# Graph attention and cross attention on 8 cores: attention vector spread from 128 rows, one more warm-up product, loads reordered, the targets' affine step moved from VectorE to GpSimd

### What does this kernel compute?

```python
def layernorm(x, eps=1e-5):                       # x: 2048 x 256
    return (x - mean(x)) / sqrt(var(x) + eps)

h = relu(layernorm(x))                            # layer 0: graph attention, 2048 nodes
h0 = h @ W
e = leaky_relu(s1[:, None] + s2[None, :], 0.2)    # s1 = h0 @ a[:256], s2 = h0 @ a[256:]
e = where(adj > 0, e, -9e15)                      # adj: 2048 x 2048 int32
x = x + elu(softmax(e, axis=1) @ h0)

hs = relu(layernorm(x))                           # layer 1: cross attention, 8 heads of 32
hs = where(node, ln1(hs), 0)
ht = where(node, ln1(h_target), 0)                # ln1: layer norm with a scale and a bias
q, k, v = (ht @ Wq + bq) / sqrt(32), hs @ Wk + bk, hs @ Wv + bv
ctx = softmax(where(adj, q k^T, -1e30)) @ v       # per head
ht = where(node, ln2(ht + where(node, ctx @ Wo + bo, 0)), 0)
return x + ht + gelu(ht @ W1) @ W2
```

### Which lines change?

The attention vector is loaded into the first row of a 128-row tile that VectorE has zeroed, and the product that spreads it runs over 128 rows and no longer over one. The dummy products after the first turnings are two instead of one. Among the loads the attention vector comes after the second group of x, the node mask before the targets, and the first adjacency tile before the key and value weights. The targets are normalised, scaled and shifted by GpSimd: it makes bias times mask first (`target_shift`), then normalises and scales, then adds. GpSimd's short work on the key and value weights (`lift`) comes behind this and no longer ahead of it.

```diff
--- before.py
+++ after.py
@@ -106,7 +106,7 @@
         node_i, node = sb("node_i", [P, NT], I32), sb("node", [P, NT])
         targets, own_x = sb("targets", [P, TT, D]), sb("own_x", [P, TT, D])
         stats, mv, rstd = sb("stats", [P, NT, 6]), sb("mv", [P, NT, 2]), sb("rstd", [P, NT])
-        less_mean, att_row = sb("less_mean", [P, XG]), sb("att_row", [1, 2 * D])
+        less_mean, att_rows = sb("less_mean", [P, XG]), sb("att_rows", [P, 2 * D])
         tstats, tmv, trstd = sb("tstats", [P, TT, 6]), sb("tmv", [P, TT, 2]), sb("trstd", [P, TT])
         least = sb("least", [P, 2 * QUAD, QUAD])
         recip = sb("recip", [P, TT, HEADS])
@@ -183,8 +183,8 @@
         w0_in, att_in, target_in, node_in, key_value_in, query_in, late_in, ffn_in, stored = sems(
             "w0_in att_in target_in node_in key_value_in query_in late_in ffn_in stored")
 
-        ident_zeroed, ident_made, ones_made, node_made, bq_scaled, lift_made, own_masked = sems(
-            "ident_zeroed ident_made ones_made node_made bq_scaled lift_made own_masked")
+        ident_zeroed, att_zeroed, ident_made, ones_made, node_made, bq_scaled, lift_made, own_masked = sems(
+            "ident_zeroed att_zeroed ident_made ones_made node_made bq_scaled lift_made own_masked")
 
         A_att, A_weights, A_stats, A_aggr, A_var, A_root, A_shift, A_first_normed, A_normed, A_turned, A_hT, A_proj, A_high, A_low, A_scores, A_spread, A_row = sems(
             "A_att A_weights A_stats A_aggr A_var A_root A_shift A_first_normed A_normed A_turned A_hT A_proj A_high A_low A_scores A_spread A_row")
@@ -194,8 +194,8 @@
         E_sum, E_inv, E_straight, E_bent, E_step, E_root, E_normed, E_turned, E_rows_a, E_rows_b, E_k, E_key, E_v, E_value = sems(
             "E_sum E_inv E_straight E_bent E_step E_root E_normed E_turned E_rows_a E_rows_b E_k E_key E_v E_value")
 
-        Q_stats, Q_var, Q_root, Q_normed, Q_affine, Q_turned, Q_copied, Q_proj, Q_whole = sems(
-            "Q_stats Q_var Q_root Q_normed Q_affine Q_turned Q_copied Q_proj Q_whole")
+        Q_stats, Q_var, Q_root, Q_shift, Q_normed, Q_affine, Q_turned, Q_copied, Q_proj, Q_whole = sems(
+            "Q_stats Q_var Q_root Q_shift Q_normed Q_affine Q_turned Q_copied Q_proj Q_whole")
 
         W_spread, W_lifted, W_high, W_low, weight_parts_made = sems("W_spread W_lifted W_high W_low weight_parts_made")
 
@@ -307,17 +307,18 @@
                 sp.dma_start(x_in_rows[:, first:end, :], x[:, first:end, :]).then_inc(x_in[g], 16)
 
             load_group(0)
-            sp.dma_start(att_row[:], attn0.rearrange("n o -> o n")).then_inc(att_in, 16)
             load_group(1)
+            sp.wait_ge(att_zeroed, 1)
+            sp.dma_start(att_rows[0:1, :], attn0.rearrange("n o -> o n")).then_inc(att_in, 16)
             sp.dma_start(w0[:, :, 0:D], W0).then_inc(w0_in, 16)
             for g in range(2, len(X_GROUPS)):
                 load_group(g)
+            sp.dma_start(node_i[:], node_cols).then_inc(node_in, 16)
             sp.dma_start(target_rows[:], h_target).then_inc(target_in, 16)
             sp.dma_start(affine_rows[:], ln1_rows.broadcast_to([P, 2, D])).then_inc(target_in, 16)
+            load_adj(0)
+            sp.dma_start(affine_cols[:], ln1_cols).then_inc(key_value_in, 16)
             sp.dma_start(key_value[:], Wkv).then_inc(key_value_in, 16)
-            sp.dma_start(affine_cols[:], ln1_cols).then_inc(key_value_in, 16)
-            load_adj(0)
-            sp.dma_start(node_i[:], node_cols).then_inc(node_in, 16)
             sp.dma_start(wq[:], Wq).then_inc(query_in, 16)
             load_adj(1)
             load_adj(2)
@@ -368,6 +369,22 @@
                 pool.wait_ge(node_made, 1)
                 pool.wait_ge(Q_root, 1)
                 pool.tensor_tensor(trstd[:], trstd[:], node[:, 0:TT], ALU.mult).then_inc(Q_root, 1)
+                pool.wait_ge(Q_root, 2)
+                for t in range(TT):
+                    pool.tensor_scalar(target_rows[:, t, :], target_rows[:, t, :], tmv[:, t, 0:1], trstd[:, t:t + 1], ALU.subtract, ALU.mult).then_inc(Q_normed, 1)
+                pool.wait_ge(Q_normed, TT)
+                pool.tensor_tensor(target_rows[:], target_rows[:], ln1s.rearrange("p (o d) -> p o d", o=1).broadcast_to([P, TT, D]), ALU.mult).then_inc(Q_affine, 1)
+                pool.wait_ge(Q_shift, TT)
+                pool.wait_ge(Q_affine, 1)
+                pool.tensor_tensor(targets[:], targets[:], target_rows[:], ALU.add).then_inc(Q_affine, 1)
+
+            def target_shift():
+
+                pool.wait_ge(node_made, 1)
+                pool.wait_ge(target_in, 32)
+                for t in range(TT):
+                    pool.tensor_scalar(targets[:, t, :], ln1b, node[:, t:t + 1], None, ALU.mult).then_inc(Q_shift, 1)
+
 
             def lift():
 
@@ -377,8 +394,9 @@
                 pool.wait_ge(lift_made, 1)
                 pool.tensor_scalar(lift_col[:], lift_col[:], 1.0 / D, None, ALU.mult).then_inc(lift_made, 1)
 
+            target_shift()
+            queries()
             lift()
-            queries()
 
             for t in range(NT):
                 pool.wait_ge(E_step, (t + 1) * POST)
@@ -434,7 +452,7 @@
 
                 pe.wait_ge(att_in, 16)
                 pe.wait_ge(ones_made, 1)
-                pe.matmul(pa[:, 1, :], minus_half[0:1, 0:1].broadcast_to([1, P]), att_row[:], start=True, stop=True).then_inc(A_att, 1)
+                pe.matmul(pa[:, 1, :], minus_half[:, 0:1].broadcast_to([P, P]), att_rows[:], start=True, stop=True).then_inc(A_att, 1)
 
             def turn_pair(p):
                 for t in (2 * p, 2 * p + 1):
@@ -479,7 +497,7 @@
                 last.then_inc(W_spread, 1)
 
             def turn_targets():
-                pe.wait_ge(Q_affine, 3)
+                pe.wait_ge(Q_affine, 2)
                 for c in range(KC):
                     for t in range(TT):
                         last = turn(pt[:, 1, c * ROWS + t * P:c * ROWS + (t + 1) * P], targets[:, t, c * P:(c + 1) * P])
@@ -645,7 +663,7 @@
             keep_warm(pa[:, 0, 0:D], 3)
             turn_pair(0)
             turn_pair(1)
-            keep_warm(pa[:, 0, 0:D], 1)
+            keep_warm(pa[:, 0, 0:D], 2)
             project_pair(0)
             project_pair(1)
             turn_group(1)
@@ -1210,18 +1228,6 @@
                 dve.wait_ge(Q_stats, 2 * TT)
                 dve.tensor_scalar(tmv[:, :, 1:2], tmv[:, :, 1:2], EPS, None, ALU.add).then_inc(Q_var, 1)
 
-            def target_affine():
-                dve.wait_ge(Q_normed, TT)
-                dve.tensor_tensor(target_rows[:], target_rows[:], ln1s.rearrange("p (o d) -> p o d", o=1).broadcast_to([P, TT, D]), ALU.mult).then_inc(Q_affine, 1)
-                dve.wait_ge(Q_affine, 1)
-                for t in range(TT):
-                    dve.scalar_tensor_tensor(out=targets[:, t, :], in0=ln1b, scalar=node[:, t:t + 1], in1=target_rows[:, t, :], op0=ALU.mult, op1=ALU.add).then_inc(Q_affine, 1)
-
-            def target_normed():
-                dve.wait_ge(Q_root, 2)
-                for t in range(TT):
-                    dve.tensor_scalar(target_rows[:, t, :], target_rows[:, t, :], tmv[:, t, 0:1], trstd[:, t:t + 1], ALU.subtract, ALU.mult).then_inc(Q_normed, 1)
-
             def mask_and_least(n, heads=range(QUAD)):
                 if step(n):
                     q, r = divmod(n, CH)
@@ -1298,6 +1304,7 @@
                 dve.wait_ge(D_ff, t + 1)
                 dve.tensor_tensor(final[:, t, :], own_x[:, t, :], pa[:, t, 0:D], ALU.add).then_inc(D_out, 1)
 
+            dve.memset(att_rows[:], 0.0).then_inc(att_zeroed, 1)
             x_rows(0)
             x_stats(0)
             x_rows(1)
@@ -1318,8 +1325,6 @@
             low_pair(3)
             target_stats()
             low_pair(4)
-            target_normed()
-            target_affine()
             low_pair(5)
             mask_edges(0)
             mask_first_scores(0)
```

### What does the profiler show before the change?

One profiled execution on the slowest core, in us unless ns is written; L12 is line 12 of the kernel. 1 busy time (PEld: TensorE's weight loads), 2 busy tenths in 40 slices (PEclk: granted clock), 3 DMA queues, 4 the chain that ended last, 5 costly groups with the idle time before them and its releaser, 6 DMA issues.

```text
span 288.4 us, 6463 instructions; the slowest of 8 cores (285.5 to 288.4 us)
## 1 busy us (share of the span) xinstructions
PE 270.5 (94%) x2418; PEld 235.2 (82%) x2418; DVE 242.4 (84%) x538; ACT 217.4 (75%) x390; POOL 71.9 (25%) x109
## 2 busy tenths in 40 slices
PE   7789778999999999999999999999799999999886
PEld 5578668889999999999999999866466665778676
DVE  3796999999989989899898966888899999969332
ACT  3445499998988898899888996334989899897441
POOL 3122000421333213321233023132089920002020
PEclk9999999999999999999999999999999999999999
DMA  6999565481431544224422000000700000000001
GB/s 136 233 240 334 204 235 186 144 315 38 148 112 72 166 153 141 88 115 168 146 77 107 0 2 2 0 1 2 273 22 2 1 2 2 2 1 3 2 0 39
DMA packets 7649, 28.22 MB, mean 98 GB/s; under 512 B 1089, under 2 KB 3649, under 8 KB 5058
## 3 DMA queue, kind: packets, MB, share of 16 engines
q1 hardware_dynamic: 7618, 27.80, 29.7%
HBM read 27.54 MB, written 0.26 MB: 96 GB/s over the span
## 4 chain that ended last, share of the span: by engine, by line
PE 67%; DVE 12%; DMA 6%; ACT 5%; issue 5%; SPq 3%; POOL 2%; DVEq 0%; POOLq 0%
PE pa L526 27%; PE pq L430 8%; PE pq L617 7%; PE pt L430 6%; DMA node_i<-in_node_cols 6%; PE pa L634 4%; PE pt L558 4%; PE pt L572 3%; ACT ring L1001 3%; PE pa L751 2%; DVE ring L1235 2%; PE pa L430 2%; DVE edge_mask L1117 2%; DVE edge L1139 2%; PE pq L731 1%
## 5 line engine op out<-in xcount | busy, mean ns | idle before, releaser
L526 PE MATMUL pa<-proj_a,weight_a 128*128 128x256 f32 x256 | 74.9, 293 | 1.0 <-DVE weight_b L1146 0.8
L526 PE MATMUL pa<-proj_a,weight_b 128*128 128x256 f32 x256 | 72.4, 283 | 0.0
L526 PE MATMUL pa<-proj_b,weight_a 128*128 128x256 f32 x256 | 72.3, 283 | 0.0
L526 PEld LDWEIGHTS pa<-proj_a,weight_a 128*128 128x128 f32 x256 | 48.7, 190 | 3.4 <-issue 3.2
L526 PEld LDWEIGHTS pa<-proj_b,weight_a 128*128 128x128 f32 x256 | 48.8, 191 | 0.0
L526 PEld LDWEIGHTS pa<-proj_a,weight_b 128*128 128x128 f32 x256 | 48.7, 190 | 0.0
L1001 ACT ACTIVATE ring<-ring,least 128x512 f32<-128x512 f32 x64 | 45.7, 718 | 1.4 <-DVE least L1235 1.4
L1146 DVE TENSOR_TENSOR weight_b<-pq,weight_a 128x1024 fp32r<-128x1024 f32 x32 | 39.1, 1223 | 6.0 <-ACT weight_a L859 5.7
L385 POOL TENSOR_TENSOR brstd<-own_var,minus_half 128x1 f32<-128x1 f32 x16 | 8.8, 549 | 126.1 <-DVE own_var L1177 126.1
L430 PE MATMUL pq<-ident,edge 128*128 128x128 f32 x256 | 33.4, 273 | 2.5 <-ACT edge L880 1.5
L1235 DVE CUSTOM_DVE_ANT_0 ring<-pq,mask,least 128x512 f32<-128x512 f32 x48 | 33.2, 747 | 2.2 <-PE pq L617 1.7
(11 more groups left out here) (183 smaller groups left out, 528.2 us busy)
## 6 DMA issues: line engine op xcount, KB each, us to landing
adj_in<-in_adj SPq DMA_DIRECT2D x18, 1024.0 KB, 5.2
x_tile<-in_x SPq DMA_DIRECT2D x16, 128.0 KB, 2.6
w<-in_W SPq DMA_DIRECT2D x2, 1024.0 KB, 7.1
x_in_rows<-in_x SPq DMA_DIRECT2D x3, 512.0 KB, 9.1
x_in_rows<-in_x SPq DMA_DIRECT2D x2, 256.0 KB, 3.0
key_value<-in_Wkv SPq DMA_DIRECT2D x1, 512.0 KB, 12.6
last_rows<-in_late_rows SPq DMA_DIRECT2D x1, 512.0 KB, 6.0
w<-in_W SPq DMA_DIRECT2D x1, 256.0 KB, 5.6
```

What stands on the lines that cost most here:

```text
L526: last = pe.matmul(pa[:, t % 2, 0:D], weights[:, h, k * P:(k + 1) * P], rows[:, j, :], start=(j == 0 and i == 0), stop=(j == NT - 1 and i ...
```

### How fast was the old version?

| | |
|---|---|
| time, median of 3 runs | 289.53 us (289.45 to 290.14) |
| the profiled execution's own time | 290.26 us |
| span of its slowest core (core 6) | 288.4 us |
| spans of cores 0 to 7 | 285.6, 287.4, 286.5, 286.2, 286.6, 286.9, 288.4, 285.5 us |
| busy on core 6 | PE 94%, DVE 84%, PEld 82%, ACT 75%, POOL 25% |
| PE busy on core 6, 20 to 38 us | 15.64 of 18.00 us |
| PE busy on core 6, 60 to 180 us | 119.31 of 120.00 us |

### What did the forecast say?

Bound by a TensorE, ScalarE and VectorE chain in the first 38 us, by TensorE from 60 us. Slowest core gains about 1.0 us, taken as 0.8 us, other terms nothing: 288.7 us, range 287.9 to 289.8.

### Did it help?

The edit cost 1.0% of the run time.

| | before | after |
|---|---|---|
| time, median of 4 runs each | 289.83 us (289.45 to 290.16) | 293.05 us (292.24 to 293.44) |
| ratio after to before | | 1.0101 (95% interval 1.0078 to 1.0124) |
| spans of cores 0 to 7, profiled execution | 285.6 to 288.4 us | 291.7, 287.3, 288.8, 290.2, 288.6, 290.5, 289.2, 289.7 us |

The change makes the kernel 1.0% slower. The first thing to read is the view of the cores: the span, and the mean clock that was granted to TensorE.

The account below looks back on a forecast made before the run.

Parts of the forecast that it names:

- VectorE's wait for the late mask, and TensorE's 1.57 us behind it, go whole.: Core 6, before the last pair: mask loaded earlier and work off VectorE remove 1.57 us; span 288.4 to about 286.9 us.
- The prediction saw that on core 1: Core 1, last pair: the same wait is 0.59 us, TensorE already the limit, nearly nothing won; span stays near 287.4 us.
- 0.8 us of the 1.0 us: Slowest core gains about 1.0 us in the profiled execution; 0.8 us taken, as the late mask may be rarer elsewhere.
- The GpSimd chain: Targets' step on GpSimd after 25.8 us: ends near 33.2 us, 1 us too late for queries, giving 290.5 us; slower 0.13.
- the spread over 128 rows may run at the full clock: Product spreading the attention vector, 2.07 us over one row on core 1: counted nothing, since x's third group sets the next turnings.
- counting nothing for the second dummy and the spread over 128 rows: Opening: second dummy costs some 0.3 to 0.45 us in a place with slack; the spread's possible full clock counts nothing.

### Why was the prediction wrong?

The prediction was 288.7 us, faster by about 0.8 us; measured were 293.05 us against 289.83 us. The direction was wrong. The main cause of the slowdown is the move of the targets' step (normalise, scale, shift) from VectorE to GpSimd: with that move alone taken back, and the spread over 128 rows, the second dummy and the new order of loads left as changed, the kernel took 290.17 us against 290.11 us of before. Most of the loss comes from GpSimd's three small operations for the lift, which now stand behind the targets: moved ahead of them, they bring the ratio to before down from 1.0101 to 1.0029.

**"VectorE's wait for the late mask, and TensorE's 1.57 us behind it, go whole."** They did go: no core waited ahead of its last pair. But the gain never reached the time, and this is the step of the sum that failed. With the targets' step on VectorE and the loads reordered those waits were gone too, yet the ratio to before was 0.9993, and the mean span of all cores fell only from 286.9 to 286.6 us. The late mask was a matter of one core of eight in one execution; on the others TensorE was already running the pairs almost without a gap. The prediction saw that on core 1, and still took 0.8 us of the 1.0 us.

**The GpSimd chain was given only as the strongest way to the other side, ending 1 us too late at a time of 290.5 us.** GpSimd's work did make the kernel slower, but not by the wait that was named. The two normalisations, the product and the addition took 3.46, 1.45 and 1.26 us where 2.4, 2.4, 1.3 and 1.3 us had been set down, so the chain was even shorter than feared and ended at 31.6 us on core 1, before the 32.2 us that the prediction took as the limit. But TensorE was there at 30.4 us and waited 1.28 us. That wait cost nothing that was resolved: a kernel whose TensorE didn't wait for the targets had a ratio of 1.0034, against 1.0029 with the wait, and stood idle 1.13 us for the first scores instead. The prediction put at nothing what the diff places behind the chain, the three tiny operations for the lift, of which TensorE needs the last: another 0.90 us. Moving those three ahead of the chain, and nothing else, took the ratio from 1.0101 to 1.0029.

**Not in the prediction: the clock.** It said that the spread over 128 rows may run at the full clock, and counted nothing for the clock anywhere. Around the two waits TensorE's granted clock fell to 0.50, the 1.2 GHz level, on three of eight cores. On core 3 the eight records of the lift's products then took 3.66 us and not 1.99 us. The stretch from the last spreading of a row to the first turning of scores took 9.15 to 9.17 us on those three cores and 7.48 to 7.50 us on three that waited as long and kept their clock: 1.67 us for one fall. Over all runs the mean clock shows falls anywhere in the kernel: 24 of 32 spans of the changed kernel had one, 13 of 136 of the kernel before (18 of 144 on another chip). A run's time is that of its slowest core, and in three of the four runs that core had a mean clock of 0.988, which in the profiled one is two falls. With five dummy products in the two waits no core fell there. The Trainium skill, page "TensorE: Matmul & The Clock Gate", section "Part 1: The HAM clock gate (the "warmup" mystery)", has the same two levels, set by how busy TensorE has recently been. The trace agrees: the clock went from 1.00 to 0.50 right behind the waits, and with the waits filled it stayed at 1.00.

It was expected that filling the waits would give back 1.7 us. A core that had fallen did get that back (the stretch took 7.05 to 7.50 us on all eight), but the time stayed at 293.51 us, since the lateness remained and in the profile other falls, near 17 and near 198 us, set the slowest core. So the fall between 32 and 38 us is shown to come from TensorE's idle time, while its own share of the 3.2 us isn't settled.

**Not in the prediction: VectorE is slowed by the work taken off it.** A scores operation on 128x512 took 1.24 to 1.65 us beside GpSimd's addition, mostly 1.35 to 1.40 us, and 0.74 us without it. That puts the first tile's scores 0.59 us later. It is about what remains when the lift's work is ahead: the spans of cores that kept their clock (a mean of 0.997 or more) have a mean of 286.9 us, and of 287.0 us where TensorE doesn't wait for the targets either, against 286.3 us with the step on VectorE. GpSimd shares its ways into SBUF with VectorE, and VectorE's instructions with two SBUF inputs are among those that contend with it: so says the Trainium skill, page "GPSIMD Engine Reference", section "1. Specifications". The trace agrees: the slowed operation has two, while the mask operation, with one, took 1.22 to 1.43 us in the kernels with the step on GpSimd and 1.22 us before. The runs show that the slowing comes with GpSimd's work; that it comes by the shared ways is argued.

In sum, by mean spans over all cores: 289.4 us for the change, 288.6 us with TensorE's waits filled, 287.4 us with the lift's work ahead, 286.6 us with the step back on VectorE. In spans of cores that kept their clock the same kernels have 288.1, 287.6, 286.9 and 286.3 us, so about 1.8 us is lost without any fall, and the falls come on top. The figures of the first two rest on few spans: 8 and 15 without a fall.

**What held:** counting nothing for the second dummy and the spread over 128 rows. They changed nothing that the times resolve (1.0010 alone; 1.0090 for the change without them against 1.0101 with them).

**Open:** what brings the falls near 17 us and near 198 us. Every core that fell near 17 us in a profile had waited for the third group of x, 0.90 to 1.88 us, but others waited 1.2 us and kept their clock. The later one was seen only on cores of kernels with the targets' step on GpSimd, seven of 40 spans in five profiles against none of 24 in the three others, and no run separated it.

### What carries over to other kernels?

When work moves to an idle engine, list everything in that engine's queue behind it and ask who waits for that: here three operations of under 1 us each, behind a chain of 6 us, cost more than the chain. Price the moved work's neighbours too: here the engine that was to be relieved ran one operation at 1.4 us and not 0.74 us, and came out later than before. And at a short wait of TensorE look at the granted clock of every core, not of the slowest alone: a kernel on eight cores pays for the unluckiest one.

### What did the runs show of the hardware?

The spread product over one row and the one over 128 rows both took about 2.07 us on a core whose TensorE was still at half clock (2.07 us before, 2.08 us after, core 1), and 1.12 and 1.02 us where it was at the full clock already (core 0 before, core 6 after). What differed is the dummies behind them, six records each: behind the product over one row they took 2.93 us on 6 of 16 cores in two profiles (1.57 us on the others), behind the one over 128 rows never more than 1.93 us on 48 cores in six profiles. So with one row the clock rose later on some cores; whether the number of rows or the other place of the load does it, no run separated. The column of the granted clock says 1.00 in that stretch; only the durations tell, so both have to be read.

A fall can also come behind the wait for the third group of x. With the spread over 128 rows and the second dummy alone changed, the granted clock of one core was 0.50 from 18 to 22 us, and eight records of a projection took 3.78 us and not 1.98 us. That being ready earlier brings such falls isn't shown: 17 of 80 spans had a fall anywhere, against 13 of 136 and, on another chip, 18 of 144 of the kernel before, and with the old opening and the rest of the change a core fell there too, after a wait of 1.88 us.

GpSimd's two normalisations with two pointer operands took 3.46 us on core 1 of the changed kernel and 2.42 us on core 0, where its product and addition in turn took 2.21 and 2.08 us and not 1.45 and 1.26 us. On core 0 VectorE was idle for most of the normalisations and made the mask and scored 128x1024 elements beside the other two (2.17 us, against 1.22 us in the kernel before). Which operation is stretched goes with what VectorE does at the time; no run took this apart.
